# Row means and variances of the second layer taken by ScalarE in two passes instead of by VectorE's statistics instructions

### What does this kernel compute?

```python
def _layernorm(x, axis=-1, eps=1e-05):
    m = jnp.mean(x, axis=axis, keepdims=True)
    v = jnp.var(x, axis=axis, keepdims=True)
    return (x - m) / jnp.sqrt(v + eps)

# x: (8, 512, 128)
xn = _layernorm(x, axis=-1)
x = x + _L0_attn_ref(xn, ...) + _L0_ffn_ref(xn, ...)
xn = _layernorm(x, axis=-1)
x = x + _L1_attn_ref(xn, ...) + _L1_ffn_ref(xn, ...)
return x
```

### What does the change do?

VectorE's `bn_stats` and `bn_aggr` go. ScalarE makes a pass of Identity over each tile with the row sum accumulated, scales the four sums to negative means, and makes a pass of Square with the negative mean as bias and the row sum of squares accumulated. `scales` on GpSimd takes those two. The places in the loops move too: both DMA issues of a chunk go one step earlier and now fall into odd steps, `row_sums` of chunk c is in ScalarE's step 2c-3, `row_squares` in its step 2c-2, and `scales` goes from GpSimd's step 2c to the end of its step 2c-1, behind `head_output`. The loops of VectorE and TensorE have otherwise the order they had.

```diff
--- before.py
+++ after.py
@@ -1368,8 +1368,8 @@
 
             wqkv, bias3, ones3, wo, col, half_neg, hq = first.wqkv, first.bias3, first.ones3, first.wo, first.col, first.half_neg, first.hq
             s_fr, s_b3 = first.s_fr, first.s_b3
-            stats, mv = t("stats", [P, NT, 6]), t("mv", [P, NT, 2])
-            ve, nmean = t("ve", [P, TT]), t("nmean", [P, TT])
+            sums, squares, nmean = t("sums", [P, NT]), t("squares", [P, NT]), t("nmean", [P, NT])
+            copies, ve = t("copies", [P, 4, F]), t("ve", [P, TT])
             rstd, nmr = t("rstd", [P, NT]), t("nmr", [P, NT])
             xn = t("xn", [P, 2, 2, F])
             xrec, xsc = t("xrec", [P, 2 * NBX]), t("xsc", [P, 2, 2 * NBX])
@@ -1393,8 +1393,8 @@
             hoT = t("hoT", [P, 2, 4, P])
             oS = t("oS", [P, 2, 2, F])
 
-            s_y0, s_x0 = sem("first_y_rows_loaded"), sem("first_rows_added")
-            s_xa, s_st, s_mv, s_ps, s_rs, s_xn = [[sem(f"rows_added{p}_{k}") for k in range(2)] for p in range(2)], sem("stats_ready"), sem("moments_ready"), sem("pool_step"), sem("scales_ready"), sem("xn_ready")
+            s_y0, s_x0, s_nm = sem("first_y_rows_loaded"), sem("first_rows_added"), sem("negative_means_ready")
+            s_xa, s_st, s_mv, s_ps, s_rs, s_xn = [[sem(f"rows_added{p}_{k}") for k in range(2)] for p in range(2)], sem("row_sums_ready"), sem("row_squares_ready"), sem("pool_step"), sem("scales_ready"), sem("xn_ready")
             s_xp = sem("xn_in_psum")
             s_xb, s_xv, s_xs, s_xS, s_xt, s_xu, s_xq = (sem("x_step"), sem("x_scaled"), sem("x_shift_step"), sem("x_shift_ready"), sem("x_shifted"),
                                                         sem("x_rounded"), sem("x_quantised"))
@@ -1436,12 +1436,12 @@
                 def scales(c):
                     at = slice(c * TT, (c + 1) * TT)
                     pool.wait_ge(s_mv, (c + 1) * TT)
+                    pool.wait_ge(s_nm, c + 1)
                     if c >= 1:
                         pool.wait_ge(s_rs, c)
-                    link(nc.gpsimd.tensor_scalar(ve[:, :], mv[:, at, 1], 1e-5, None, ALU.add))
+                    link(nc.gpsimd.tensor_scalar(ve[:, :], squares[:, at], 1.0 / F, 1e-5, ALU.mult, ALU.add))
                     link(nc.gpsimd.tensor_tensor(rstd[:, at], ve[:, :], half_neg[:, :], ALU.pow))
-                    link(nc.gpsimd.tensor_scalar(nmean[:, :], mv[:, at, 0], -1.0, None, ALU.mult))
-                    nc.gpsimd.tensor_tensor(nmr[:, at], nmean[:, :], rstd[:, at], ALU.mult).then_inc(s_rs, 1)
+                    nc.gpsimd.tensor_tensor(nmr[:, at], nmean[:, at], rstd[:, at], ALU.mult).then_inc(s_rs, 1)
 
                 def rows_in(c, k):
                     if c == 0:
@@ -1503,9 +1503,9 @@
                                             ALU.mult).then_inc(s_hq, 1)
 
                 for s in range(FIRST, LAST):
-                    for c in chunks(s + 4):
+                    for c in chunks(s + 5):
                         rows_in(c, 0)
-                    for c in chunks(s + 2):
+                    for c in chunks(s + 3):
                         rows_in(c, 1)
                     for j in pairs(s, 4):
                         pv_product(j, 0)
@@ -1515,31 +1515,22 @@
                         pv_product(j, 1)
                     for j in pairs(s, 2):
                         x_back(j)
-                    for c in chunks(s):
-                        scales(c)
                     for j in pairs(s, 4):
                         h_back(j)
                         head_output(j)
+                    for c in chunks(s + 1):
+                        scales(c)
 
             def layer1_vector(dve):
                 link = Chain(dve, s_xb)
                 hlink = Chain(dve, s_hb)
 
-                def moments(c):
-                    if c == 0:
-                        dve.wait_ge(s_y0, 16)
-                        for k in range(2):
-                            if k == 1:
-                                dve.wait_ge(s_x0, 1)
-                            nc.vector.tensor_tensor(x_tok[:, 0:TT, :], x_tok[:, 0:TT, :], first.y0[:, :, k, :], ALU.add).then_inc(s_x0, 1)
-                        dve.wait_ge(s_x0, 2)
-                    else:
-                        dve.wait_ge(s_xa[c % 2][1], 16 * ((c + 1) // 2))
-                    for r in range(c * TT, (c + 1) * TT):
-                        nc.vector.bn_stats(stats[:, r, :], x_tok[:, r, :]).then_inc(s_st, 1)
-                    for r in range(c * TT, (c + 1) * TT):
-                        dve.wait_ge(s_st, r + 1)
-                        nc.vector.bn_aggr(mv[:, r, :], stats[:, r, :]).then_inc(s_mv, 1)
+                def first_rows():
+                    dve.wait_ge(s_y0, 16)
+                    for k in range(2):
+                        if k == 1:
+                            dve.wait_ge(s_x0, 1)
+                        nc.vector.tensor_tensor(x_tok[:, 0:TT, :], x_tok[:, 0:TT, :], first.y0[:, :, k, :], ALU.add).then_inc(s_x0, 1)
 
                 def x_scale(j):
                     xab = ps[:, X, XAB:XAB + 2 * NBX]
@@ -1616,6 +1607,7 @@
                     nc.vector.tensor_tensor(ht[:, j % 2, :].rearrange("p (k n) -> p k n", k=2), h_psum,
                                             hS[:, j % 2, :].rearrange("p (k n) -> p k n", k=2), ALU.add).then_inc(s_ht, 1)
 
+                first_rows()
                 dve.wait_ge(s_fr, 5)
                 for s in range(FIRST, LAST):
                     for j in pairs(s, 4):
@@ -1624,8 +1616,6 @@
                         x_scale(j)
                     for j in pairs(s, 4):
                         h_shifted(j)
-                    for c in chunks(s):
-                        moments(c)
                     for j in pairs(s, 3):
                         qk_products(j)
                     for j in pairs(s, 4):
@@ -1649,6 +1639,27 @@
                     nc.scalar.activation(tmp[1], tmp[0], ACT.Relu, bias=col[:, 1:2]).then_inc(done, 1)
                     act.wait_ge(done, n + 2)
                     nc.scalar.activation(dst, tmp[1], ACT.Identity, bias=col[:, 0:1]).then_inc(final, 1)
+
+                def row_sums(c):
+                    if c == 0:
+                        act.wait_ge(s_x0, 2)
+                    else:
+                        act.wait_ge(s_xa[c % 2][1], 16 * ((c + 1) // 2))
+                    for r in range(c * TT, (c + 1) * TT):
+                        if r >= 2:
+                            act.wait_ge(s_st, r - 1)
+                        nc.scalar.activation(copies[:, r % 2, :], x_tok[:, r, :], ACT.Identity, accum_out=sums[:, r:r + 1]).then_inc(s_st, 1)
+
+                def row_squares(c):
+                    at = slice(c * TT, (c + 1) * TT)
+                    act.wait_ge(s_st, (c + 1) * TT)
+                    nc.scalar.mul(nmean[:, at], sums[:, at], -1.0 / F).then_inc(s_nm, 1)
+                    act.wait_ge(s_nm, c + 1)
+                    for r in range(c * TT, (c + 1) * TT):
+                        if r >= 2:
+                            act.wait_ge(s_mv, r - 1)
+                        nc.scalar.activation(copies[:, 2 + r % 2, :], x_tok[:, r, :], ACT.Square, bias=nmean[:, r:r + 1],
+                                             accum_out=squares[:, r:r + 1]).then_inc(s_mv, 1)
 
                 def normalise(j):
                     act.wait_ge(s_rs, j // 2 + 1)
@@ -1722,6 +1733,8 @@
                 for s in range(FIRST, LAST):
                     for j in pairs(s, 4):
                         ho_out(j, 1)
+                    for c in chunks(s + 3):
+                        row_sums(c)
                     for j in pairs(s, 0):
                         normalise(j)
                     for j in pairs(s, 2):
@@ -1742,6 +1755,8 @@
                         result(j, 0)
                     for j in pairs(s, 1):
                         silu(j, 1)
+                    for c in chunks(s + 2):
+                        row_squares(c)
                     for j in pairs(s, 0):
                         x_shift(j)
 
```

### What does the profiler show before the change?

The page is one execution under the profiler, slowest core; times in us unless marked ns, Lnnn a source line. Parts: engine busy times, 40 slices in busy tenths (PEclk is TensorE's granted clock), DMA queues, the critical chain, the costliest instruction groups (busy, mean ns, idle before and its releaser), DMA issues. The chain is left out here.

```text
span 1099.7 us, 16710 instructions
## 1 busy us (share of the span) xinstructions
PE 956.0 (87%) x4773; PEld 539.0 (49%) x4773; DVE 882.4 (80%) x1412; ACT 699.6 (64%) x1278; POOL 662.1 (60%) x619
## 2 busy tenths in 40 slices
PE   3675999999899999998499999999189999999994
PEld 2451223233333333332277777777056667677773
DVE  6575888987788878886389998998269999999992
ACT  4461666676667767677377777776156666767751
POOL 7761111143434444334258888886659999999894
PEclk9785899999999999999799999999689999999996
DMA  3673303040303040300344444441410111100000
GB/s 96 193 218 108 66 14 57 4 74 17 75 17 74 17 76 24 69 17 4 100 122 133 143 142 144 141 122 58 83 21 6 25 29 25 20 6 10 11 5 15
DMA packets 77802, 70.96 MB, mean 65 GB/s; under 512 B 14425, under 2 KB 68444, under 8 KB 76828
## 3 DMA queue, kind: packets, MB, share of 16 engines
q1 hardware_dynamic: 63324, 55.50, 19.6%
q0 software_dynamic: 12384, 14.04, 5.8%
q10 hardware_dynamic: 2016, 0.50, 0.2%
HBM read 50.86 MB, written 24.96 MB: 69 GB/s over the span
## 5 line engine op out<-in xcount | busy, mean ns | idle before, releaser
L718 DVE TENSOR_REDUCE mx_a<-ps 128x1 f32<-128x512 f32 x512 | 323.7, 682 | 75.9 <-PE ps L913 73.7
L642 ACT ACTIVATE PR_a<-ps 128x512 f32<-128x512 f32 x512 | 272.5, 601 | 110.3 <-PE ps L933 103.5
L913 PE MATMUL ps<-KS,QZ 96*128 96x512 bf16 x512 | 203.8, 400 | 23.4 <-PEq L119 11.4
L933 PE MATMUL ps<-QZ,KS 99*128 99x512 bf16 x512 | 195.4, 387 | 11.0 <-ACT PR_a L642 9.8
L156 POOL TENSOR_TENSOR mrow_a<-nm_a,unit_col 16x128 bf16<-16x128 f32 x32 | 12.4, 389 | 255.9 <-ACT nm_a L648 255.9
L1478 POOL TENSOR_TENSOR pv<-ex,qkv 128x2048 f32<-128x2048 f32 x32 | 150.6, 4708 | 11.8 <-ACT ex L1709 11.7
L913 PEld LDWEIGHTS ps<-KS,QZ 96*128 96x128 bf16 x512 | 50.3, 98 | 186.5 <-DVE mx_a L718 133.5
L945 PE MATMUL ps<-PR_a,VA 128*32 128x512 f32 x1024 | 137.3, 608 | 0.7 <-ACT PR_a L642 0.7
L1786 PE MATMUL ps<-prod,ident 128*128 128x256 f32 x512 | 114.2, 381 | 8.1 <-issue 7.5
L1146 POOL TENSOR_TENSOR w_lo_e<-raw_e,w_hi_e 128x512 fp32r<-128x512 f32 x69 | 95.4, 1394 | 40.1 <-ACT w_hi_e L1175 38.8
L1152 POOL DMA_INDIRECT ytok<-yt_e,dest_e x92 | 94.0, 1022 | 31.4 <-issue 24.1
(11 more groups left out here) (239 smaller groups left out, 1789.1 us busy)
## 6 DMA issues: line engine op xcount, KB each, us to landing
QZ<-qscr SPq DMA_DIRECT2D x96, 64.0 KB
xs<-in_blank SPq DMA_DIRECT2D x8, 759.0 KB, 6.3
xt_e<-xs SPq DMA_DIRECT2D x23, 264.0 KB
raw_e<-in_W1a SPq DMA_DIRECT2D x23, 256.0 KB, 2.9
raw_e<-in_W1b SPq DMA_DIRECT2D x23, 256.0 KB, 3.3
raw_e<-in_W SPq DMA_DIRECT2D x23, 256.0 KB, 3.6
x_tok<-ytok POOLq DMA_DIRECT2D x14, 256.0 KB, 5.1
qscr<-part_p SPq DMA_DIRECT2D x16, 192.0 KB, 4.0
```

The source lines that it names most:

```text
L642: nc.scalar.activation(PR[:, u % 2, j, :], ps[:, pos % 3, :], ACT.Exp, scale=scale).then_inc(s_pr, 1)
L718: nc.vector.reduce_max(mx[:, g % 2, col:col + 1], ps[:, max_bank(g, u, i), :], AX.X).then_inc(s_mxr, 1)
L913: nc.tensor.matmul(ps[:, max_bank(g, u, i), :], q[:, qt * P:(qt + 1) * P], kk, start=True, stop=True).then_inc(s_mxp, 1)
L933: nc.tensor.matmul(ps[:, pos % 3, :], k[:, kt * P:(kt + 1) * P], q, start=True, stop=True).then_inc(s_sc, 1)
```

### How long did it take before?

| what | value |
|---|---|
| median of three runs | 1101.33 us (1100.93 to 1101.54) |
| the profiled execution, its own time | 1101.5 us |
| its span in the profile | 1099.7 us |
| busy, whole span: TensorE, VectorE, ScalarE, GpSimd | 956.0, 882.4, 699.6, 662.1 us |
| busy from 860 to 900 us: TensorE, VectorE, ScalarE, GpSimd | 37.39, 37.80, 25.26, 39.18 us of 40 |
| the same from 980 to 1020 us | 38.68, 38.95, 27.00, 37.93 us of 40 |
| `rstd` of `scales` (L1442) in the chain of waits for chunks 2 to 7, begin | 830.12, 865.14, 900.21, 935.27, 969.11, 1002.89 us |

### What was expected?

The prediction took GpSimd to bound the second layer. From 1101.3 us it added 48 for stalls, 4 for the fill and 2 for TensorE's clock, less 2.6 for a dropped GpSimd instruction: about 1153 us, range 1136 to 1172.

### Did it help?

The kernel now needs 5.1% more time.

| kernel | median us | runs | span of the profiled execution, us | mean granted TensorE clock |
|---|---|---|---|---|
| before | 1101.43 | 1100.93 to 1105.99 (4) | 1099.7 | 0.94 |
| changed | 1156.35 | 1153.57 to 1158.22 (4) | 1151.7 | 0.917 |

The changed kernel is slower: the ratio is 1.051, 95% interval [1.0482, 1.0538]. The medians differ by 54.9 us, the two profiled spans by 52.0 us.

A forecast was written before the change was run, and what follows sets the result against it.

The forecast's parts named there:

- GpSimd bounds the layer: Second layer: GpSimd busy 39.01 of 40 us, VectorE follows it, so taking statistics off VectorE buys almost nothing by itself.
- round trip: GpSimd's scales wait for squares behind ScalarE work needing GpSimd's preceding output: some 8 us for chunks 2 to 7, 48 us.
- TensorE, idle in each stall: TensorE, left idle while GpSimd waits, may get a lower clock: a few us more, 2 in the sum.
- The fill of the pipeline: At the fill, ScalarE takes chunk 1's sums, whose rows land late, ahead of the first normalisation: about 4 us more.
- One small GpSimd instruction less: On GpSimd one small instruction goes, 0.33 us start to next, times 8 chunks: 2.6 us gained.
- The way to the other side: ScalarE far enough ahead that scales never wait; shorter GpSimd and VectorE work shows, 1098 us; chance of faster 0.03.

### Why was the prediction right?

**The measured outcome and its main cause.** The kernel went from 1101.4 to 1156.35 us because GpSimd, which sets the pace of the second layer, now waits in every chunk for ScalarE's squares, and from chunk 3 on ScalarE takes them behind work that itself needs GpSimd's instruction immediately ahead of the wait. The trace shows this idle time as 53.6 us where before there was none. About 10 us of the loss came on top, because TensorE went idle in these waits and then ran at a lower clock. Taking the squares one step earlier in ScalarE's loop, with nothing else altered, brought the time to 1101.98 us, that of the kernel before.

The forecast was 1153 us with a range of 1136 to 1172. Point by point:

- *GpSimd bounds the layer, so relieving VectorE buys almost nothing.* Held. With the round trip removed and all statistics on ScalarE, the ratio to the kernel before was 1.0006 [0.9978, 1.0033]. VectorE's busy time fell from 882.4 to 873.3 us in that kernel, and the time did not move. That GpSimd bounds the whole layer is too broad, though. In the kernel before, in the last part of the layer, TensorE is the fuller engine (39.22 of 40 us busy, against 35.48 for GpSimd; they stand first and last of the five busy times):

```profile
1020.00:1060.00 40.00, 39.22 (x196) 28.64 (x195) 37.53 (x43) 28.28 (x49) 35.48 (x22) 1.00 0.04 11
```

- *Each of chunks 2 to 7 has a stall of about 8 us, by a round trip, that counts in full, 48 us.* Right in kind for chunks 3 to 7, a little large. The idle time was 7.53 to 7.59 us for chunks 3 to 7 and 12.64 us for chunk 2. The part up to the end of the second gate was 5.7 us as read; the squares follow each other at 0.39 us, the read of the accumulator (0.19 us) partly hidden in that, so four of them and the scaling come to 1.9 us, where about 2.3 had been assumed. At chunk 2 there is no round trip, because no head output exists yet: GpSimd's last instruction ahead of the wait ended at 811.18 us, and it waited only because ScalarE came to the squares (821.85 to 823.73 us) behind the exponentials, the copies and two gates of its own order. GpSimd would have waited for the first exponentials anyway: these ended at 817.86 us, the product started at 825.35 instead of some 0.1 us behind them, which is 7.4 us. That this is close to the 8 us put down for the chunk is luck. For the others, take the times from the start of GpSimd's first product with the values of one pair of tiles to that of the next pair. A stall falls between an odd pair (1, 3, 5, 7, 9) and the next even one. These intervals, set against those of the kernel with the squares one step earlier, are 25.20, 24.33, 24.32, 24.31, 24.30 against 17.73, 17.74, 17.73, 16.72, 16.69 us, 35.9 us in all. Together 43.3 us. In the kernel whose TensorE was kept busy with constant products these five intervals were 25.33, 25.34, 25.32, 24.30 and 24.30 us, 38.0 us in all above those without the stall, or 7.6 us each: with the clock held, the stalls count in full. With the squares half-way in ScalarE's step the stalls were 3.9 us and the time 1126.75 us.
- *TensorE, idle in each stall, may be granted a lower clock: 2 us.* This is the mis-sized term; nothing read from the kernel before gave its size. It was 10 to 12 us. TensorE did nothing for 8.0 us, then ran at 0.50 of full speed (1.2 GHz), and the 32 matrix instructions of the score products took 8.6 to 10.2 us instead of 7.14. Behind the stalls the interval from even to odd pair (2 to 3, up to 10 to 11) was 19.16, 19.59, 18.15, 19.08 and 19.57 us, against 16.81, 16.82, 16.58, 16.57 and 16.58 without the stall, which is 12.2 us. With constant products put into the idle stretches the stalls stayed and the time fell to 1143.94 us, a ratio to the kernel before of 1.0414 instead of 1.051, or 10.6 us less.
- *The fill of the pipeline costs about 4 us, because ScalarE takes the sums of chunk 1, whose rows land late, ahead of the first normalisation.* Right in kind, too large. The changed kernel's first exponentials came 1.8 us later, counted from the last scatter of the stage ahead (39.5 against 37.6 us to the point where the first product could start). The rows of chunk 1 did land late, and ScalarE stood idle 2.11 us for them, but part was caught up while the pipeline filled (how was not followed).
- *One small GpSimd instruction less, 2.6 us gained.* From the start of its first product with the values to that of the last one, the kernel with the squares earlier was 3.3 us quicker than the kernel before. From pair 0 on, though, only the scales of chunks 2 to 7 are left, so 0.33 us each accounts for about 2 of it; the rest was not taken apart.

The sum of the measured parts is 43.3 + 12.2 + 1.8 - 3.3 = 54.0 us from the last scatter to the last pair's product, and less 2.1 us for stages ahead that ran shorter in this trace it is 51.9 us, against a difference of the spans of 52.0 us. If the stalls are sized by the kernel with TensorE kept busy instead, they are 45.4 us and the clock 10.3 us, with nearly the same sum. So the total came out near the forecast partly by luck, because errors cancelled: stalls and fill 5 to 7 us too high, the clock 8 to 10 us too low.

The way to the other side that the prediction named, ScalarE far enough ahead that the scales never wait, did not happen in this order. It is what the kernel with the squares one step earlier does, and that kernel ended at 1102, not at the 1098 us named. The 3.3 us that it gained from pair 0 on were spent ahead of it: its first product of the layer started 42.1 us after the last scatter of the stage ahead, against 37.6 us in the kernel before.

### What carries over to other kernels?

In a software pipeline of several in-order engines, follow each new semaphore wait back through the other engine's instruction order, not through the data alone: the squares needed nothing from GpSimd's head output, but they stood behind a copy that did. A producer has to stand ahead, in its own engine's order, of everything that depends on the consumer's last instructions; here one place in a loop was worth 54 us (1156.35 against 1101.98 us). And a stall on the engine that sets the pace has a second price where it leaves TensorE idle: compare the length of identical matrix instructions ahead of it and behind it.

### What did the runs show of the hardware that had not been expected?

- Short idle stretches of TensorE went with a lower clock. In the kernel before, the score products behind idle stretches of 1.6 us took 7.14 us; with only the scales put back to their old place in GpSimd's order they took 8.83 us behind 2.5 to 2.7 us, and the granted clock of the 5 us in question (920 to 925 us) was 0.66; in the changed kernel they took up to 10.2 us behind 8.0 us. With the stretch filled they took 7.14 us again. But the length of the idle stretch does not decide it alone. In the kernel with the squares taken half-way in ScalarE's step, the score products of pairs 3 and 5 follow the same instructions of TensorE and the same idle time, and only the first ones were slow:

```profile
864.64 8.83 PE L1801 MATMUL ps<-prod,ident 128*128 128x256 f32 x32 [2.62 <-issue]
...
903.53 7.14 PE L1801 MATMUL ps<-prod,ident 128*128 128x256 f32 x32 [2.62 <-issue]
```

What made the difference there is not shown by any run.
- Recorded durations on GpSimd can overlap. In the kernel before, some products have 5.5 us instead of 4.5 us, and the next instruction starts before the recorded end:

```profile
922.36 5.54 POOL L1478 TENSOR_TENSOR pv<-ex,qkv 128x2048 f32<-128x2048 f32 x1
...
926.84 2.20 POOL L161 TENSOR_TENSOR prod<-qkv 128x256 f32<-128x256 f32 x2
```

From start to start it is 4.48 us, as for the products recorded with 4.5 us. The busy times of GpSimd (662.1 us before, 657.9 after) are therefore no measure of what the change took off that engine. The Trainium skill, page "Perfetto Trace Analysis", section "GPSIMD Engine Instruction", advises to time these instructions by start-to-start spacing; this trace agrees.
- A product of fp32 operands, called once, is recorded as two matrix instructions (32 calls, 64 records, 13.98 us). This made the first filler twice too long: with 32 constant products in each idle stretch the kernel took 1173.92 us, more than the 1156.35 us without them.
